# Two sets of probability tiles instead of one, and a new hand-written order of entries, in a four-layer cross-attention kernel

## The chip, the core and the metric

The kernel runs on one core of a Trainium2 chip. The metric is the device time of one execution in microseconds (us), lower is better; for the kernel before it is the median of three runs.

## What is computed

Four attention layers follow each other on a stream x of shape (4, 1024, 256). Layers 0 and 2 ("wide") have 16 heads of 64 and no norm; layers 1 and 3 ("narrow") have RMSNorm ahead of the query, 16 heads of 16 and 4 groups of keys. All four read keys and values from the same context of 154 tokens.

```
# wide layer (0 and 2); col_bias is -20 * (1 - mask) on two pairs of key columns
q = x @ Wq; k = ctx @ Wk; v = ctx @ Wv            # 16 heads of 64
probs = softmax(q k^T / 8 + col_bias)
x = (probs @ v) @ Wo + bo + x
# narrow layer (1 and 3)
xn = x * rsqrt(mean(x * x) + 1e-5) * norm_w
q = xn @ wq; k = ctx @ wk; v = ctx @ wv           # 16 query heads of 16, 4 key heads
x = x + (softmax(q k^T / 4) @ v) @ wo
```

## The kernel before

The program has three parts. `prepare` transposes the stream, makes keys and values for all layers and splits weights into a high and a low part. `run_layers`, where the change lies, does the attention. `store_outputs` transposes the stream back.

`run_layers` keeps the stream as two halves of 512 tokens for each of 4 batch elements, feature-major. One **window** w (0 to 7) is one batch element through one pair of layers; w is 0 to 3 for layers 0 and 1, 4 to 7 for layers 2 and 3. A window has four **chunks** of four **steps**: steps 0 to 3 are the wide layer on the first half (chunk 0), 4 to 7 the narrow layer on the second half *of the window before* (chunk 1; it is absent in window 0 and alone, with what is left of window 7, in window 8), 8 to 11 the wide layer on the second half (chunk 2), 12 to 15 the narrow layer on the first half (chunk 3). A step n does four heads. A chunk's result leaves its attention long before it is normalised and projected, so each window overlaps with its neighbours.

What every engine issues, and in which order, is one hand-written list, `ORDER`. Each engine walks the same list and issues its own part of each entry, so all five in-order queues (PE, DVE, ACT, POOL, SP) stand in the order of this list; semaphores do the rest. An entry with a "+" or "-" belongs to the next or the last window. The entries of a step n:

- `query n k`: six PE matmuls of x_hi, x_lo with the weights into a bank of `general`; ACT copies two halves to `q_pair` (L1041, L1042); DVE makes `q_aux` and the low part (L1182 to L1185).
- `max n k` (k 0 to 7): PE scores of 128 tokens into `general` (L1290 wide, L1294 narrow), DVE takes the row maxima into `tops` (L1195).
- `turn n`: PE transposes the maxima (L1301); ACT writes them negated into `q_aux` (L1064), four times for a wide step.
- `rest n`, `score n k`: PE puts scores of 128 keys x 512 tokens in one of two banks of `score_ps`; ACT takes the exponent (L1054), for `score` into the tile `probs`, for `rest` (the last 26 keys) into `probs_rest`.
- `value n k`: PE multiplies the probabilities with the values into `out_ps`, wide steps add the sums in `sum_ps`; ACT keeps the results in `kept` (L1076).

The entries of a chunk c: `sums` (ACT and SP send the softmax sums through memory in HBM so that DVE can invert them on 128 partitions), `inverse` (DVE, then SP stores the result and spreads a first part of it with DMAs), `scale c k` (POOL multiplies `kept`, L1151; SP spreads the next part only when this is done), `norm c k` (ACT copies `kept` to `a_hi`, L1090), `low c k` (DVE, `a_lo`), `output c k` (PE projection into `general`, DVE adds it to x). `squares`, `square` and `rate` are the RMS norm ahead of a narrow chunk (POOL takes the power, L1144), `early` and `split` load and split x for a wide chunk (POOL makes `x_lo`, L1139). `nkeys`, `wkeys` are DMAs on SP that load the next keys.

`general` has three banks, handed out in the order of the list to query, max, turn, output, square and rate. So the third such use after a query reuses its bank, and PE waits there until DVE has read the query.

With one tile `probs` of four heads, ACT's exponents of step n wait until PE has done the last value entry of step n-1, which still reads it:

```
before_w, before = back_step(it, n, 3 if what == "rest" else 1)
wait(act, pe_value.sem, pe_value.after(before_w, "value", before, 1))
```

Of the kernel before, what the change touches and what calls it, by code (L numbers as in the profile page):

```python
# [504 lines left out]
def tile_key(tile):  # L505
# [12 lines left out]
    rest 0, max 1 0, score 0 0, max 1 1, max 1 2, score 0 1, max 1 3, score 0 2, max 1 4, max 1 5,  # L518
        score 0 3, max 1 6, value 0 0, max 1 7, norm 2- 2, low 2- 2, query 2 0, turn 1, value 0 1,
        output 2- 2, norm 2- 3, max 2 0, low 2- 3, query 2 1,  # L520
    rest 1, score 1 0, output 2- 3, score 1 1, max 2 1, squares 1, score 1 2, max 2 2, max 2 3, value 1 0,
        max 2 4, max 2 5, square 1, sums 3-, score 1 3, max 2 6, max 2 7, query 3 0, query 3 1, turn 2,
        value 1 1, rate 1, max 3 0,
    rest 2, inverse 3-, max 3 1, max 3 2, max 3 3, early 2, score 2 0, max 3 4, score 2 1, scale 3- 0,
        max 3 5, max 3 6, score 2 2, max 3 7, score 2 3, query 4 0, turn 3, value 2 0, value 2 1, max 4 0,
        max 4 1, max 4 2,
    rest 3, max 4 3, max 4 4, max 4 5, score 3 0, max 4 6, score 3 1, max 4 7, max 5 0, norm 3- 0,
        score 3 2, max 5 1, score 3 3, low 3- 0, max 5 2, query 6 0, turn 4, scale 3- 1, value 3 0,
        max 5 3, value 3 1, max 5 4, sums 0, max 5 5, max 5 6,
    rest 4, score 4 0, max 5 7, output 3- 0, turn 5, max 6 0, score 4 1, max 6 1, max 6 2, score 4 2,  # L530
        max 6 3, max 6 4, score 4 3, max 6 5,
    rest 5, max 6 6, max 6 7, inverse 0, value 4 1, max 7 0, max 7 1, split 2, score 5 0, max 7 2,
        score 5 1, max 7 3, turn 6, norm 3- 1, max 7 4, score 5 2, max 7 5, score 5 3, max 7 6, max 7 7,
# [5 lines left out]
        max 9 0, max 9 1, norm 0 1,  # L539
    rest 8, low 0 1, max 9 2, max 9 3, query 9 1, score 8 0, sums 1, score 8 1, output 0 1, norm 0 2,  # L540
        value 8 0, max 9 4, score 8 2, max 9 5, max 9 6, score 8 3, max 9 7, nkeys 0 0, low 0 2,
        query 10 0, nkeys 0 1, turn 9, nkeys 0 2, value 8 1, output 0 2, max 10 0, norm 0 3, low 0 3,
        query 10 1,
    rest 9, score 9 0, output 0 3, score 9 1, max 10 1, max 10 2, squares 3, score 9 2, nkeys 0 3,
        max 10 3, value 9 0, max 10 4, max 10 5, square 3, score 9 3, max 10 6, max 10 7, query 11 0,
        query 11 1, turn 10, value 9 1, rate 3, inverse 1, max 11 0, max 11 1,
    rest 10, max 11 2, max 11 3, score 10 0, max 11 4, score 10 1, max 11 5, max 11 6, score 10 2,
        max 11 7, score 10 3, query 12 0, value 10 0, turn 11, scale 1 0, value 10 1, max 12 0, max 12 1,
        max 12 2,
    rest 11, max 12 3, score 11 0, max 12 4, max 12 5, score 11 1, max 12 6, max 12 7, score 11 2,  # L550
        max 13 0, score 11 3, max 13 1, max 13 2, norm 1 0, value 11 0, max 13 3, early 0+, low 1 0,
        max 13 4, query 14 0, turn 12, value 11 1, max 13 5, sums 2, scale 1 1,
    rest 12, wkeys 0+ 0, max 13 6, max 13 7, max 14 0, score 12 0, output 1 0, turn 13, score 12 1,
        max 14 1, score 12 2, max 14 2, max 14 3, max 14 4, score 12 3, norm 1 1, max 14 5, max 14 6,
    rest 13, inverse 2, value 12 1, low 1 1, split 0+, max 14 7, score 13 0, max 15 0, max 15 1,
        score 13 1, output 1 1, scale 2 0, wkeys 0+ 1, turn 14, score 13 2, score 13 3, max 15 2, max 15 3,
        query 0+ 0, wkeys 0+ 2,
    rest 14, value 13 1, max 15 4, max 15 5, wkeys 0+ 3, score 14 0, score 14 1, norm 2 0, max 15 6,
        scale 2 1, max 15 7, scale 2 2, max 0+ 0, score 14 2, max 0+ 1, turn 15, low 2 0, score 14 3,
        scale 2 3, max 0+ 2, query 0+ 1,  # L560
    rest 15, output 2 0, value 14 1, score 15 0, max 0+ 3, score 15 1, max 0+ 4, max 0+ 5, norm 2 1,
        score 15 2, score 15 3, max 0+ 6, max 0+ 7, low 2 1, query 1+ 0, turn 0+, query 1+ 1, value 15 1,
# [942 lines left out]
```

How the kernel before makes its waits and increments, by code:

```python
        def wait_piece_free(eng, i):  # L170
            j = i - SETS
            if j < 0:
                return
            if used(j):
                eng.wait_ge(s_mm, last_job[j] + 1)
            else:
                stored = sum(not used(k) for k in range(j))
                eng.wait_ge(s_wst[stored % 4], 32 * (stored // 4 + 1))
# [1 line left out]
        def store_job(sp, n):  # L181
            i, kind, what = jobs[n]
            p, stored = pieces[i][0], s_st[n % OUTS]
            sp.wait_ge(s_ev, n + 1)
            if kind in ("k", "nk"):
                m = P if kind == "k" else KVN * DN
                for name, buf in (("hi", kout_hi), ("hib", kout_hib), ("lob", kout_lob)):
# [16 lines left out]
        @block.vector  # L205
        def _(dve):
            for k in range(KCT):
                dve.wait_ge(s_ct, k + 1)
                for half, (a, z) in enumerate(((0, 512), (512, ALLK))):
                    bank = (k % 2) * 2 + half
                    nc.vector.tensor_copy(ctx_hi[:, k, a:z], ps[:, bank, 0:z - a]).then_inc(s_cs, 1)
                dve.wait_ge(s_cs, 4 * k + 2)
                for half, (a, z) in enumerate(((0, 512), (512, ALLK))):
                    bank = (k % 2) * 2 + half
                    nc.vector.tensor_tensor(ctx_lo[:, k, a:z], ps[:, bank, 0:z - a], ctx_hi[:, k, a:z], ALU.subtract).then_inc(s_cs, 1)
            def take_stream(x):
                dve.wait_ge(s_xt, x + 1)
                if x >= 2:
                    dve.wait_ge(s_xs[x % 2], 16 * (x // 2))
                for k in range(KC):
```

## Time and profile before

| | |
|---|---|
| median of 3 runs | 1842.65 us (1836.5 to 1844.34) |
| profiled execution: its own time | 1840.65 us |
| its span, first to last instruction | 1838.9 us |
| busy share of PE, DVE, ACT, POOL | 90%, 67%, 56%, 25% |
| mean granted TensorE clock | 0.954 |

The span has three parts: `prepare` up to 222 us, `run_layers` to 1810 us, `store_outputs` after that. A busy share counts an engine as busy while an instruction of it runs; PE's matmuls overlap, so the start-to-start distance of entries says more than their durations. In a timeline the number in brackets is how long the engine was idle before the row, and what released it.

### The profile page before, as it was taken

Reading aid. Unit: us, or ns where it says so; the run is one execution under the profiler, and the core shown is the slowest. Engines: PE = TensorE matmul, PEld = TensorE weight load, DVE = VectorE, ACT = ScalarE, POOL = GpSimd, SP = SyncE. Lnnn points to the kernel's source line nnn. Section 1 sums busy time; section 2 is a strip of 40 time slices with the busy share of each in tenths; the row PEclk is TensorE's granted clock in tenths of the full one; section 3 lists DMA queues with packets and bytes.
Section 4 is the critical chain, followed back from the end, with each engine's and each line's share of the span. In section 5 each row is a group of like instructions: output and inputs, shape, how many; then the busy total and the mean of one; then the engine's idle time right before and its main releaser. Section 6 shows DMA issues by size and latency. Waiting matters only on the chain. (4 is left out here: it accounts for less than half of the span.)

```text
span 1838.9 us, 29698 instructions
## 1 busy us (share of the span) xinstructions
PE 1658.9 (90%) x10732; PEld 898.9 (49%) x10732; DVE 1226.8 (67%) x2370; ACT 1023.5 (56%) x1729; POOL 462.2 (25%) x327
## 2 busy tenths in 40 slices
PE   5898587999999999999999998999999999998553
PEld 5787443444544554444544454545454545453322
DVE  4438564666868776778776866777877787776332
ACT  2111054676766676667666765676667666765131
POOL 4233302122322231223132322131313131312201
PEclk9889698999999999999999999999999999999786
DMA  8976362041215121513253225221513151212105
GB/s 271 317 259 231 115 151 49 24 92 37 75 36 120 30 76 34 117 32 77 68 121 89 67 44 109 52 80 33 106 43 78 35 105 44 78 35 63 29 20 200
DMA packets 177816, 167.39 MB, mean 91 GB/s; under 512 B 91649, under 2 KB 132989, under 8 KB 176136
## 3 DMA queue, kind: packets, MB, share of 16 engines
q1 hardware_dynamic: 175368, 155.01, 32.9%
...
q14 instruction: 57, 0.47, 0.1%
...
## 5 line engine op out<-in xcount | busy, mean ns | idle before, releaser
L1195 DVE TENSOR_REDUCE tops<-general 128x2 bf16<-128x308 f32 x1024 | 434.3, 472 | 107.7 <-PE general L1290 50.4
L1054 ACT ACTIVATE probs<-score_ps 128x512 f32<-128x512 f32 x512 | 299.3, 598 | 175.4 <-PE score_ps L1330 160.5
L1151 POOL TENSOR_TENSOR kept<-kept,inv_b 128x512 f32<-128x512 f32 x128 | 167.0, 1326 | 427.3 <-DMA inv_b<-scratch_inverses 427.3
L1182 DVE CAST q_aux<-q_pair 64x512 bf16<-64x512 f32 x160 | 81.3, 508 | 191.5 <-ACT q_pair L1042 190.6
L1064 ACT ACTIVATE q_aux<-general 4x512 bf16<-4x512 bf16 x320 | 187.5, 586 | 29.2 <-PE general L1301 23.6
L1041 ACT ACTIVATE q_pair<-general 64x512 fp32r<-64x512 f32 x160 | 94.6, 591 | 157.1 <-PE general L1275 156.0
L1139 POOL TENSOR_TENSOR x_lo<-xn,x_hi 128x1024 fp32r<-128x1024 f32 x32 | 75.8, 2369 | 328.2 <-ACT x_hi L1022 184.4
L1290 PE MATMUL general<-w_top,q_aux 128*128 128x154 bf16 x1024 | 130.9, 234 | 27.7 <-DVE q_pair L1185 16.9
L1228 DVE TENSOR_TENSOR x<-general,x 128x512 f32<-128x512 f32 x160 | 106.8, 689 | 69.3 <-PE general L1389 68.2
L1090 ACT ACTIVATE a_hi<-kept 128x512 fp32r<-128x512 f32 x160 | 93.6, 624 | 103.1 <-PE general L1389 41.3
L1208 DVE TENSOR_TENSOR a_lo<-kept,a_hi 128x512 fp32r<-128x512 f32 x160 | 121.7, 793 | 39.4 <-ACT a_hi L1090 38.8
L1294 PE MATMUL general<-n_top,q_aux 128*128 128x308 bf16 x512 | 124.5, 302 | 23.5 <-DVE q_pair L1185 16.5
L1076 ACT ACTIVATE kept<-out_ps 128x512 f32<-128x512 f32 x192 | 104.3, 595 | 68.8 <-PE sum_ps L1359 50.0
L1290 PEld LDWEIGHTS general<-w_top,q_aux 128*128 128x128 bf16 x1024 | 79.3, 99 | 120.4 <-issue 63.0
L1345 PE MATMUL out_ps<-probs,w_val 128*64 128x512 f32 x512 | 136.1, 616 | 0.0
L1151 POOL TENSOR_TENSOR kept<-kept,inv_n 128x512 f32<-128x512 f32 x64 | 83.6, 1327 | 193.6 <-DMA inv_n<-scratch_inverses 193.6
L1275 PE MATMUL general<-x_hi,wq_hi 128*128 128x512 f32 x256 | 115.1, 450 | 18.7 <-POOL x_lo L1139 18.6
L1329 PE MATMUL score_ps<-q_pair,n_pair 128*128 128x512 f32 x256 | 125.5, 504 | 0.7 <-ACT probs L1054 0.6
L1329 PE MATMUL score_ps<-q_pair,w_pair 128*128 128x512 f32 x256 | 122.2, 481 | 0.3
L1389 PE MATMUL general<-a_hi,wo_hi 128*128 128x512 f32 x256 | 112.3, 439 | 10.0 <-DVE a_lo L1208 8.0
L1184 DVE TENSOR_TENSOR q_pair<-general,q_pair 64x512 fp32r<-64x512 f32 x160 | 109.4, 684 | 5.0
L1185 DVE TENSOR_TENSOR q_pair<-general,q_pair 64x512 fp32r<-64x512 f32 x160 | 110.9, 693 | 2.2
...
## 6 DMA issues: line engine op xcount, KB each, us to landing
inv_b<-scratch_inverses SPq DMA_DIRECT2D x128, 256.0 KB, 4.8
...
inv_n<-scratch_inverses SPq DMA_DIRECT2D x256, 32.0 KB, 1.8
...
```

The costliest lines, as they stand in the source:

```text
L1054: nc.scalar.activation(dst, score_ps[:, number % 2, :], ACT.Exp, scale=scale).then_inc(act_exp.sem, 1)
L1064: last = nc.scalar.activation(q_aux[a:a + 4, half_of(n), slot(n), j, :], ps[0:4].bitcast(BF16)[:, 0:TOK], ACT.Copy, scale=-1.0)
L1151: last = nc.gpsimd.tensor_tensor(tiles[i], tiles[i], (inv_b, inv_n)[n % 2][:, i, :], ALU.mult)
L1185: last = nc.vector.tensor_tensor(q_pair[0:64, s, j + 1, :], ps[64:P], q_pair[64:P, s, j + 1, :], ALU.subtract)
L1195: last = nc.vector.tensor_reduce(tops[:, n % 2, sub, 2 * pair:2 * pair + 2], src, AX_X, ALU.max)
L1208: last = nc.vector.tensor_tensor(a_lo[:, i, :], kept[:, place(tile), :], a_hi[:, i, :], ALU.subtract)
L1275: last = nc.tensor.matmul(ps, l, r, start=(i == 0), stop=(i == len(pairs) - 1))
L1290: last = nc.tensor.matmul(ps[:, i * KEYS:(i + 1) * KEYS], q[:, 2 * pair + i, sub], w_top[:, 4 * (n % 4) + 2 * pair + i, :], start=True, st ...
L1294: last = nc.tensor.matmul(ps[:, 0:2 * KEYS], q[:, n % 2, sub], n_top[:, h:h + 2, :].rearrange("p h k -> p (h k)"), start=True, stop=True)
L1329: nc.tensor.matmul(ps, keys[0], q_pair[:, s, unit, :], start=True, stop=False)
L1345: last = nc.tensor.matmul(out_ps[64 * i:64 * i + 64, k, :], w_val[:, h * DW:(h + 1) * DW], probs[:, 2 * k + i, :], start=True, stop=False, ...
L1389: last = nc.tensor.matmul(ps, l, r, start=(i == 0), stop=(i == len(pairs) - 1))
```

## The change

`probs` gets two sets of four tiles, chosen by n % 2, and the exponents of a step wait for the values of two steps back. And `ORDER` is replaced. The new list has the same entries in another order. It is two lines shorter, so line numbers after it fall by 2.

```diff
-        probs = sb("probs", [P, 4, TOK])
+        probs = sb("probs", [P, 2, 4, TOK])
...
-                    before_w, before = back_step(it, n, 3 if what == "rest" else 1)
+                    before_w, before = back_step(it, n, 3 if what == "rest" else 2)
...
-                        dst = probs[:, k, :]
+                        dst = probs[:, n % 2, k, :]
...
-    rest 5, max 6 6, max 6 7, inverse 0, value 4 1, max 7 0, max 7 1, split 2, score 5 0, max 7 2,
...
-        scale 0 0, low 3- 1, query 8 0, turn 7, query 8 1,
-    rest 6, value 5 1, score 6 0, score 6 1, output 3- 1, score 6 2, scale 0 1, max 8 0, scale 0 2,
-        score 6 3, max 8 1,
-    rest 7, norm 0 0, max 8 2, value 6 1, score 7 0, max 8 3, score 7 1, max 8 4, max 8 5, max 8 6,
-        score 7 2, max 8 7, score 7 3, low 0 0, query 9 0, turn 8, value 7 1, output 0 0, scale 0 3,
...
+    rest 6, scale 0 0, max 7 6, max 7 7, score 6 0, query 8 0, score 6 1, norm 0 0, scale 0 1, low 0 0,
+        turn 7, query 8 1, value 5 1, score 6 2, score 6 3, output 0 0,
+    rest 7, max 8 0, max 8 1, score 7 0, max 8 2, max 8 3, score 7 1, max 8 4, max 8 5, norm 0 1,
...
```

(The matmuls of `value` read `probs[:, n % 2, ...]` in the same way.)

Three places show what the list now does to the queues.

ACT in window 0, from the copies of chunk 0's last values to the exponents of step 8 (`a_hi` is `norm 0 k`, `q_pair` a query's copies, `q_aux` `turn 8`). Before:

```order
72 L1076 ACTIVATE kept<-out_ps 128x512 x2
73 L1082 ACTIVATE wide_sums<-sum_ps 128x512
74 L1022 ACTIVATE x_hi<-xn 128x1024
75 L1041 ACTIVATE q_pair<-general 64x512
76 L1042 ACTIVATE q_pair<-general 64x512
77 L1041 ACTIVATE q_pair<-general 64x512
78 L1042 ACTIVATE q_pair<-general 64x512
79 L1090 ACTIVATE a_hi<-kept 128x512 x2
80 L1041 ACTIVATE q_pair<-general 64x512
81 L1042 ACTIVATE q_pair<-general 64x512
82 L1064 ACTIVATE q_aux<-general 4x512 x4
```

And now:

```order
75 L1020 ACTIVATE x_hi<-xn 128x1024
76 L1039 ACTIVATE q_pair<-general 64x512
77 L1040 ACTIVATE q_pair<-general 64x512
78 L1088 ACTIVATE a_hi<-kept 128x512 x2
79 L1039 ACTIVATE q_pair<-general 64x512
80 L1040 ACTIVATE q_pair<-general 64x512
81 L1088 ACTIVATE a_hi<-kept 128x512 x2
82 L1039 ACTIVATE q_pair<-general 64x512
83 L1040 ACTIVATE q_pair<-general 64x512
84 L1062 ACTIVATE q_aux<-general 4x512 x4
```

`norm 0 0` has moved ahead of the copies of `query 8 1`, and `norm 0 1` ahead of those of `query 9 0` and of `turn 8`.

PE at the same place: before, the 16 matmuls of `max 8 0` to `max 8 7`, `query 9 0` and `turn 8` stand between `query 8 1` and `output 0 0` (its first rows are the last two).

```order
948 L1275 MATMUL general<-x_hi,wq_lo 128x512
949 L1290 MATMUL general<-w_top,q_aux 128x154 x16
950 L1275 MATMUL general<-x_hi,wq_hi 128x512
...
956 L1301 MATMUL general<-ident_bf,tops 4x128 x4
957 L1389 MATMUL general<-a_hi,wo_hi 128x512
958 L1389 MATMUL general<-a_lo,wo_hi 128x512
```

Now `output 0 0` follows `query 8 1` directly, and the maxima come after it:

```order
945 L1273 MATMUL general<-x_lo,wq_hi 128x512
946 L1273 MATMUL general<-x_hi,wq_lo 128x512
947 L1387 MATMUL general<-a_hi,wo_hi 128x512
...
958 L1387 MATMUL general<-a_hi,wo_lo 128x512
959 L1288 MATMUL general<-w_top,q_aux 128x154 x16
```

The last place is POOL in window 1, from chunk 0's scalings (`inv_b`) to the `x_lo` that `query 12 0` needs. Before:

```order
65 L1151 TENSOR_TENSOR kept<-kept,inv_b 128x512 x8
66 L1144 TENSOR_TENSOR rate<-meansq,power 128x4
67 L1139 TENSOR_TENSOR x_lo<-xn,x_hi 128x1024
68 L1151 TENSOR_TENSOR kept<-kept,inv_n 128x512 x2
69 L1155 TENSOR_TENSOR kept<-kept 128x512
```

And now:

```order
65 L1149 TENSOR_TENSOR kept<-kept,inv_b 128x512 x8
66 L1149 TENSOR_TENSOR kept<-kept,inv_n 128x512 x2
67 L1153 TENSOR_TENSOR kept<-kept 128x512
68 L1142 TENSOR_TENSOR rate<-meansq,power 128x4
69 L1137 TENSOR_TENSOR x_lo<-xn,x_hi 128x1024
```

`scale 1 0` has moved ahead of the power of `square 3`. On SP, the store and spread that it waits for (`inverse 1`) have moved from behind all 53 loads of `nkeys` to behind 27 of them, and the remaining 26 now come after it.

## Rows read from the trace of the kernel before

**Rows 1.** 420 to 1600 us: length, busy PE, PEld, DVE, ACT, POOL, clock, DMA.

```profile
420.00:1600.00 1180.00, 1146.42 (x7770) 578.30 (x7768) 879.59 (x1666) 782.54 (x1344) 305.52 (x216) 1.00 0.30 68
```

**Rows 2.** Waits of PE, 420 to 1600 us: total us, times, longest.

```profile
PE general L1294 <- DVE q_pair L1185: 10.8, 10, 1.6
PE general L1290 <- DVE q_pair L1185: 10.0, 16, 1.1
```

**Rows 3.** Waits of ACT, 420 to 1600 us, the longest in total.

```profile
ACT probs L1054 <- PE score_ps L1330: 129.1, 135, 3.1
```

**Rows 4.** Timeline of PE in window 0: start, us, line, form, [idle before].

```profile
293.88 0.79 PE L1275 MATMUL general<-x_hi,wq_hi 128*128 128x512 f32 x1 [5.20 <-POOL x_lo L1139]
...
299.17 0.39 PE L1290 MATMUL general<-w_top,q_aux 128*128 128x154 bf16 x2
...
308.78 0.79 PE L1389 MATMUL general<-a_hi,wo_hi 128*128 128x512 f32 x1
...
313.81 1.07 PE L1318 MATMUL score_ps<-q_pair,w_rest 128*32 128x512 f32 x8
```

**Rows 5.** Timeline of ACT in window 0.

```profile
304.54 1.15 ACT L1090 ACTIVATE a_hi<-kept 128x512 fp32r<-128x512 f32 x2 [3.93 <-POOL kept L1151]
308.37 0.59 ACT L1041 ACTIVATE q_pair<-general 64x512 fp32r<-64x512 f32 x1 [2.68 <-PE general L1275]
...
309.59 2.38 ACT L1064 ACTIVATE q_aux<-general 4x512 bf16<-4x512 bf16 x4
```

**Rows 6.** Timeline of DVE in window 0: eight maxima, then `low 0 0`.

```profile
302.94 3.18 DVE L1195 TENSOR_REDUCE tops<-general 128x2 bf16<-128x308 f32 x8
306.15 1.29 DVE L1208 TENSOR_TENSOR a_lo<-kept,a_hi 128x512 fp32r<-128x512 f32 x2
```

**Rows 7.** Timeline of POOL: `scale 0 1`, window 0; `x_lo` and `scale 1 0`, window 4.

```profile
310.33 2.52 POOL L1151 TENSOR_TENSOR kept<-kept,inv_b 128x512 f32<-128x512 f32 x2 [5.82 <-DMA inv_b<-scratch_inverses]
...
1092.28 2.37 POOL L1139 TENSOR_TENSOR x_lo<-xn,x_hi 128x1024 fp32r<-128x1024 f32 x1 [9.33 <-ACT x_hi L1035]
1098.66 2.51 POOL L1151 TENSOR_TENSOR kept<-kept,inv_n 128x512 f32<-128x512 f32 x2 [4.02 <-DMA inv_n<-scratch_inverses]
1101.25 1.28 POOL L1155 TENSOR_TENSOR kept<-kept 128x512 f32<-128x512 f32 x1
```

**Rows 8.** Timeline of PE: window 1 after `query 14 0`; window 4, `output 0 0`, `rate 3`, `query 12 0`.

```profile
553.94 0.43 PE L1294 MATMUL general<-n_top,q_aux 128*128 128x308 bf16 x2 [1.19 <-DVE q_pair L1185]
...
1049.90 0.51 PE L1389 MATMUL general<-a_hi,wo_hi 128*128 128x512 f32 x1
...
1052.89 0.45 PE L1290 MATMUL general<-w_top,q_aux 128*128 128x154 bf16 x4
...
1088.64 0.65 PE L1403 MATMUL general<-ident,rate 128*128 128x128 f32 x4
...
1090.30 1.06 PE L1318 MATMUL score_ps<-q_pair,w_rest 128*32 128x512 f32 x8
...
1092.06 0.47 PE L1329 MATMUL score_ps<-q_pair,w_pair 128*128 128x512 f32 x1
...
1094.90 0.47 PE L1275 MATMUL general<-x_hi,nq_hi 128*128 128x512 f32 x1
...
1096.47 1.08 PE L1345 MATMUL out_ps<-probs,w_val 128*64 128x512 f32 x4
```

**Rows 9.** Timeline of SP's DMA issues, window 4: chunk 1's sums, 53 `nkeys` loads, `inverse 1`.

```profile
1056.96 1.15 SPq L932 DMA_DIRECT2D scratch_sums<-kept  x2
...
1062.72 0.43 SPq L855 DMA_DIRECT2D n_pair<-scratch_nk_hi  x1
...
1089.46 0.40 SPq L855 DMA_DIRECT2D n_val_rest<-scratch_nv_rest  x1
1091.60 0.34 SPq L943 DMA_DIRECT2D scratch_inverses<-inv  x1
1093.08 13.02 SPq L917 DMA_DIRECT2D inv_n<-scratch_inverses  x16
```

More of the change, by code:

```diff
@@ L517 @@
 ORDER = """
[L518 to L529, printed above, removed]
+    rest 0, max 1 0, score 0 0, max 1 1, max 1 2, score 0 1, max 1 3, max 1 4, score 0 2, max 1 5,
+        score 0 3, norm 2- 2, max 1 6, max 1 7, low 2- 2, value 0 0, turn 1, query 2 0, query 2 1,
@@ new lines @@
+    rest 1, score 1 0, output 2- 2, norm 2- 3, value 0 1, low 2- 3, max 2 0, max 2 1, sums 3-, score 1 1,
+        output 2- 3, max 2 2, max 2 3, value 1 0, squares 1, max 2 4, score 1 2, max 2 5, score 1 3,
+        max 2 6, square 1, inverse 3-, max 2 7, query 3 0, query 3 1, turn 2, value 1 1, rate 1, max 3 0,
+        max 3 1, scale 3- 0,
+    rest 2, max 3 2, score 2 0, max 3 3, max 3 4, max 3 5, score 2 1, max 3 6, max 3 7, score 2 2,
+        score 2 3, query 4 0, turn 3, value 2 0, norm 3- 0, value 2 1, max 4 0, max 4 1, max 4 2,
@@ L530 @@
+    rest 3, max 4 3, max 4 4, scale 3- 1, max 4 5, score 3 0, max 4 6, score 3 1, max 4 7, early 2,
+        max 5 0, score 3 2, low 3- 0, max 5 1, score 3 3, max 5 2, query 6 0, value 3 0, turn 4, max 5 3,
+        value 3 1, max 5 4, max 5 5, max 5 6, sums 0,
     rest 4, score 4 0, max 5 7, output 3- 0, turn 5, max 6 0, score 4 1, max 6 1, max 6 2, score 4 2,
         max 6 3, max 6 4, score 4 3, max 6 5,
-    rest 5, max 6 6, max 6 7, inverse 0, value 4 1, max 7 0, max 7 1, split 2, score 5 0, max 7 2,
-        score 5 1, max 7 3, turn 6, norm 3- 1, max 7 4, score 5 2, max 7 5, score 5 3, max 7 6, max 7 7,
-        scale 0 0, low 3- 1, query 8 0, turn 7, query 8 1,
@@ L535 @@
-    rest 6, value 5 1, score 6 0, score 6 1, output 3- 1, score 6 2, scale 0 1, max 8 0, scale 0 2,
-        score 6 3, max 8 1,
-    rest 7, norm 0 0, max 8 2, value 6 1, score 7 0, max 8 3, score 7 1, max 8 4, max 8 5, max 8 6,
-        score 7 2, max 8 7, score 7 3, low 0 0, query 9 0, turn 8, value 7 1, output 0 0, scale 0 3,
[L539 to L562, printed above, removed]
+    rest 5, inverse 0, max 6 6, max 6 7, norm 3- 1, score 5 0, max 7 0, split 2, value 4 1, max 7 1,
+        max 7 2, score 5 1, turn 6, score 5 2, low 3- 1, max 7 3, max 7 4, score 5 3, max 7 5, output 3- 1,
@@ new lines @@
+    rest 6, scale 0 0, max 7 6, max 7 7, score 6 0, query 8 0, score 6 1, norm 0 0, scale 0 1, low 0 0,
+        turn 7, query 8 1, value 5 1, score 6 2, score 6 3, output 0 0,
+    rest 7, max 8 0, max 8 1, score 7 0, max 8 2, max 8 3, score 7 1, max 8 4, max 8 5, norm 0 1,
+        score 7 2, score 7 3, max 8 6, max 8 7, low 0 1, query 9 0, turn 8, query 9 1, value 6 1,
+        value 7 1,
+    rest 8, sums 1, output 0 1, scale 0 2, score 8 0, nkeys 0 0, max 9 0, score 8 1, nkeys 0 1, norm 0 2,
+        max 9 1, max 9 2, score 8 2, max 9 3, max 9 4, score 8 3, max 9 5, value 8 0, inverse 1, max 9 6,
+        max 9 7, nkeys 0 2, scale 0 3, low 0 2, query 10 0, query 10 1, turn 9, value 8 1, nkeys 0 3,
+        output 0 2, scale 1 0, max 10 0, norm 0 3, max 10 1,
@@ new lines @@
+    rest 9, low 0 3, score 9 0, max 10 2, max 10 3, max 10 4, score 9 1, score 9 2, output 0 3, max 10 5,
+        max 10 6, value 9 0, squares 3, score 9 3, max 10 7, query 11 0, query 11 1, turn 10, value 9 1,
+        square 3,
+    rest 10, score 10 0, max 11 0, max 11 1, rate 3, score 10 1, max 11 2, max 11 3, max 11 4, max 11 5,
+        score 10 2, max 11 6, norm 1 0, max 11 7, score 10 3, low 1 0, value 10 0, turn 11, query 12 0,
+        scale 1 1, value 10 1, early 0+,
+    rest 11, max 12 0, max 12 1, max 12 2, score 11 0, max 12 3, score 11 1, max 12 4, max 12 5,
+        score 11 2, max 12 6, score 11 3, max 12 7, max 13 0, value 11 0, max 13 1, max 13 2, query 14 0,
+        split 0+, turn 12, value 11 1, max 13 3, max 13 4, sums 2, max 13 5,
@@ new lines @@
+    rest 12, max 13 6, score 12 0, max 13 7, output 1 0, turn 13, score 12 1, max 14 0, wkeys 0+ 0,
+        score 12 2, max 14 1, max 14 2, max 14 3, score 12 3, max 14 4,
+    rest 13, max 14 5, max 14 6, inverse 2, score 13 0, max 14 7, max 15 0, value 12 1, max 15 1, max 15 2,
+        norm 1 1, score 13 1, turn 14, score 13 2, low 1 1, max 15 3, max 15 4, score 13 3, output 1 1,
+        query 0+ 0,
+    rest 14, scale 2 0, score 14 0, value 13 1, score 14 1, norm 2 0, wkeys 0+ 1, max 15 5, wkeys 0+ 2,
+        max 15 6, max 15 7, score 14 2, wkeys 0+ 3, scale 2 1, max 0+ 0, max 0+ 1, max 0+ 2, turn 15,
+        low 2 0, scale 2 2, score 14 3, max 0+ 3, query 0+ 1,
@@ L563 @@
+    rest 15, output 2 0, score 15 0, score 15 1, norm 2 1, value 14 1, max 0+ 4, max 0+ 5, score 15 2,
+        scale 2 3, max 0+ 6, score 15 3, max 0+ 7, low 2 1, query 1+ 0, turn 0+, query 1+ 1, value 15 1,
         output 2 1
@@ L1344, in do @@
                             h = 4 * g + 2 * k + i
-                            last = nc.tensor.matmul(out_ps[64 * i:64 * i + 64, k, :], w_val[:, h * DW:(h + 1) * DW], probs[:, 2 * k + i, :],
+                            last = nc.tensor.matmul(out_ps[64 * i:64 * i + 64, k, :], w_val[:, h * DW:(h + 1) * DW], probs[:, n % 2, 2 * k + i, :],
                                                     start=True, stop=False, skip_group_check=True)
@@ L1364, in do @@
                             at = 32 * block_of(n, j)
-                            last = nc.tensor.matmul(out[at:at + 32], n_val[:, g, :], probs[:, j, :],
+                            last = nc.tensor.matmul(out[at:at + 32], n_val[:, g, :], probs[:, n % 2, j, :],
                                                     start=True, stop=False, skip_group_check=True)
```

2 lines of the change are left out of this document (1 added, 1 removed).

## Prediction

> **What bounds the kernel now.** I read the span in windows first, then who waits for whom, then the timelines of single engines. Between 420 and 1600 us, where a whole window repeats, TensorE is busy 1146.42 of 1180 us at the full granted clock (1.00, so 2.4 GHz) [rows 1]. DVE, at 879.59, and ACT, at 782.54, have a quarter and a third of the time free. So this stage is bound by PE. Its work cannot change: the list holds the same entries. The whole of PE's idle time there is 33.6 us. `run_layers` has eight windows of about 186 us, so the idle time is 5.3 us in each. That is the most a new order can give back in a window.
>
> What is PE idle for? The two largest waits, 20.8 us of the 33.6, are for DVE's `q_pair` [rows 2]: a `max` wants a bank of `general` from which DVE has not yet read a query. They have nothing to do with `probs`. ACT's largest wait at the exponents is for the scores from PE, 129.1 us in 135 pieces [rows 3]. Values do not appear as what the exponents wait for. So the wait that the second set of tiles loosens is worth nothing by itself in the order of before. What it can bring, it brings through the list.
>
> **The change part by part.**
>
> *Second set of tiles, wait of two steps back.* No instruction is added. A wait that was met when ACT came to it stays met. Price: 0, and no gain in itself.
>
> *The list in window 0.* Here the new order costs time. Window 0 has no chunk 1, so after chunk 0's last values PE goes straight on to chunk 2's first queries, while the chain of sums, inverse and `scale 0 0` runs beside it. Before, PE does both halves of `query 8`, from 293.88 to 299.17 us, then eight maxima, `query 9 0` and `turn 8`, and comes to `output 0 0` at 308.78 [rows 4]. ACT begins `norm 0 0` at 304.54, when POOL is done, after 3.93 us of waiting [rows 5], and DVE's `low 0 0` takes 1.29 us [rows 6]. Nothing in that chain gets faster. Now `output 0 0` stands right behind `query 8 1`. It can start at 304.54 + 1.15 + 1.29, about 307.1, so PE has nothing to do from 299.2 on: 7.9 us. The output takes 3.0 us at full clock (1049.90 to 1052.89) [rows 8]. At the half clock it would take 12 x 0.43, 5.1 us, the distance in which the twelve matmuls of `query 8` follow each other (293.88 to 299.17, 0.44 each) [rows 4]. I take the half clock, since those came after an idle stretch of 5.20 us [rows 4]: the output ends at 312.2.
>
> The Trainium skill, in TensorE: Matmul & The Clock Gate, What's actually happening, says that the throttled clock is the default and that activity releases it. By that rule the output runs at 1.2 GHz, as in the row; if it did not hold, the sum would be 2 us less.
>
> Behind it: DVE adds the second half (half of the 1.29 us that `low` takes for two such tiles, 0.7), then takes eight maxima in 3.18 us [rows 6], to 316.1. `query 9 0` ends on PE near 316.9. ACT copies it (2 x 0.59) and writes `turn 8` (2.38) [rows 5]: 320.5. Only then can `rest 8` start, which started at 313.81 before [rows 4]. Some of this is not lost: `query 9 1` (1.57, from 1094.90 to 1096.47 [rows 8]) is already done by then, and two maxima (0.2 each on PE) are not. Loss: 320.5 - 313.8 - 1.2 = 5.5 us. With the full clock it is 3.5. If PE stops once more before `output 0 1`, whose `scale 0 1` ends at 312.85 [rows 7] and whose `low` stands behind the maxima on DVE, it is 8. What follows is bound by PE again, so the loss stays.
>
> *The list in windows 1 to 7.* Three places get tighter.
> - After `query 14 0`, the third use of a bank was `max 13 6`, where PE stood idle for 1.19 us [rows 8]. It is now `max 13 4`, and `rest 12` no longer lies between, two matmuls of 512 columns at the 0.26 us in which those of a query follow each other (1.57 / 6): +0.5 us.
> - `rate 3` to `query 12 0` took 6.3 us of PE time (1088.64 to 1094.90) [rows 8], and `x_lo` was ready at 1092.28 + 2.37 = 1094.65 [rows 7]: 6.0 us are needed. Now `rest 10`, `score 10 0` and two maxima go ahead of the rate (1.8 from 1090.30 to 1092.06, plus 0.4 for the score) and `value 10 0` (1.08) and `turn 11` (0.3, an estimate by its four short matmuls) come between: 6.3 - 2.2 + 1.4 = 5.5 us, so 0.5 us short.
> - SP and POOL carry chunk 1's inverse much earlier, and POOL's power for `rate 3` stands behind it. Count from the end of `value 7 1`, 1049.90, which is where `output 0 0` starts [rows 8]. The sums were issued 7.1 us later, held up by a spread that now comes after them; without it I estimate 2 (ACT's two copies into `kept` at 0.6 each, and the wait for them). The first `nkeys` load came 5.8 us after the sums (1056.96, 1062.72) [rows 9]; with a spread in between, 6.2 (the spread takes the place of two other loads in the row). Then 27 loads at 0.51 (53 of them from 1062.72 to 1089.46): 13.9. From the store of the inverse (1091.60) to the end of `scale 1 0` (1101.25 + 1.28) it is 10.9 us [rows 7, 9]. Sum: 33.0 us. The point at which POOL must be free is the end of `square 3`. `query 12 0` started at 45.0; `output 0 0` (3.0) and `query 9 1` (1.6) now come before the mark, `value 10 0` and `turn 11` (1.4) behind it: 41.8. Off that go the 6.3 and the 1.4 from `rate 3` to the query, which leaves 34.1. So it is met by about 1 us. The other 26 loads end at 2 + 6.2 + 13.9 + 5 (inverse, half of 13.02 less a wait [rows 9]) + 13.3 = 40.4 against 41.8, met as well, with landing by about nothing. I put 0 to 1.5 us on it and take 0.
>
> Against these +1.0 us stand gains that I can name only by kind: more work now stands between the queries 8, 9 and 11 and the reuse of their banks, in both halves, which goes at the 3.3 us per window that PE waits for `q_pair` [rows 2]. That is at most 5.3 us, at least 0. I take 1.0, so a window comes out even, with ends of -3 and +3, as the places that I can name differ by 0.5 us each and not by whole waits.
>
> *The end.* Windows 7 and 8 hang on the same chains in the same order; 0.
>
> **Sum.** 0 + 5.5 + 7 x 0 = +5.5 us. On the profiled execution's own time of 1840.65 that is 1846.2; its time lies 2.0 under the median of the three runs, so against 1842.65 I say 1848.
>
> **The rivals.**
> - *Only the start costs (forecast), 1848 us.* Chance 0.45, with the steady windows between -2 and +0.5 us each: 1834 to 1852.
> - *The list closes PE's idle time, faster.* If half of the 5.3 us per window goes, that is 7 x 2.65 = 18.6, less 5.5 at the start: 1842.65 - 13 = 1830. For it: the waits on `q_pair` are spread over 26 places, which a better order can fill. Against it: it must bring 2.1 us per window (14.7 in all) before it shows as over 0.5%, and the two tightest places are as tight as before. Chance 0.25.
> - *SP's chain arrives late, slower.* One mechanism: `scale 1 0` stands ahead of the power on POOL, behind 27 loads on SP. It decides from a delay of 1.1 us on. If it is 3 us late (27 loads at 0.62 us and not 0.51), PE waits 2 us at `rate 3`, 7 times: 14, and with 5.5 that makes 1842.65 + 19.5 = 1862. The Trainium skill, in TensorE: Matmul & The Clock Gate, Architectural detail: the array is 16x 32x32, calls the queues of ScalarE, VectorE and GpSimd strictly in order; the row in which ACT stood 3.93 us for POOL and began the query's copies only after `norm` agrees, and it is what makes this rival possible. Chance 0.30.
>
> **How the numbers follow.** A run of this kernel can tell about 0.5%, 9.2 us, from no change. The forecast at +5.5 lies inside it, so: faster 0.25, same 0.45, slower 0.30. Each rival has half of its chance beyond its own time (1830 and 1862), so a range of 1828 to 1864 leaves out a little over 0.1 on either side; the forecast's own range is 1834 to 1852.
>
> **What would show it.** In the changed kernel's profile: PE idle for some 7 to 8 us just ahead of the first `output 0 0` matmul, released by DVE's `a_lo`, and `rest 8` of window 0 near 320 us; ACT's exponents still waiting for PE alone; PE busy between 420 and 1600 us within 20 us of 1146; POOL's power for `rate 3` directly after DVE's `meansq` and not after a late `scale 1 0`. It is wrong if PE is busy over 1165 us there (faster), or if PE waits for POOL's `rate` in each window (slower), or if window 0 reaches `rest 8` before 316 us.

## The result and the profile after

The changed kernel takes 1858.8 us (median of 4 runs, 1853.86 to 1863.55) against 1840.24 us for the kernel before (4 runs on the same chip, 1836.5 to 1844.34). The ratio is 1.010, with a 95% interval of 1.0062 to 1.0138: slower by about 18.6 us, 1%. The execution profiled took 1860.87 us, with a span of 1859.0. The helper lines of `run_layers` now stand two lines higher than before (L1206 is `a_lo`, L1193 `tops`, L1137 `x_lo`, L1387 `output`).

The changed kernel by stretches, with the columns of [rows 1] (length, busy PE, PEld, DVE, ACT, POOL, granted clock, DMA share, GB/s):

```profile
222.00:330.00 108.00, 80.15 (x480) 41.19 (x480) 54.98 (x109) 49.85 (x86) 17.84 (x21) 0.84 0.38 93
...
420.00:1600.00 1180.00, 1136.41 (x7694) 575.42 (x7692) 868.79 (x1636) 768.24 (x1322) 304.76 (x214) 0.99 0.28 67
```

The first of them in the kernel before:

```profile
222.00:330.00 108.00, 86.54 (x530) 42.89 (x531) 58.43 (x137) 54.50 (x93) 19.98 (x25) 0.86 0.41 95
```

Between 420 and 1600 us PE is busy 1136.41 of 1180 us where it was 1146.42, and does 7694 matmuls where it did 7770, 1% fewer [rows 1]. Windows still follow each other on PE, so this is where most of the loss is.

What PE waits for in the same stretch (total us, times, longest), against [rows 2]:

```profile
PE general L1387 <- DVE tops L1193: 9.4, 6, 1.6
PE general L1387 <- DVE q_pair L1183: 6.6, 15, 1.4
PE general L1288 <- DVE xn L1237: 5.4, 6, 1.1
PE general L1292 <- DVE q_pair L1183: 5.2, 3, 1.8
PE general L1288 <- DVE q_pair L1183: 5.2, 8, 0.7
```

The waits for `q_pair` of [rows 2], 20.8 us at maxima, are down to 10.4 there, with 6.6 more at outputs. Two groups are new, each with one wait in each of six windows: an output that wants a bank whose maximum DVE has not yet taken (9.4), and a maximum that wants the bank of the rate, which DVE has not read into `xn` (5.4).

ACT's largest waits, against [rows 3]. The exponents still wait for scores, not for values:

```profile
ACT q_pair L1039 <- PE general L1273: 96.7, 83, 2.9
ACT probs L1052 <- PE score_ps L1328: 68.2, 134, 2.9
```

**Window 0**, PE, against [rows 4]: the start of `query 8 0`, `output 0 0`, `query 9 0` and `rest 8`.

```profile
291.66 0.79 PE L1273 MATMUL general<-x_hi,wq_hi 128*128 128x512 f32 x1 [5.20 <-POOL x_lo L1137]
...
304.63 0.77 PE L1387 MATMUL general<-a_hi,wo_hi 128*128 128x512 f32 x1 [7.64 <-issue]
305.20 0.63 PE L1387 MATMUL general<-a_lo,wo_hi 128*128 128x512 f32 x1
305.63 0.63 PE L1387 MATMUL general<-a_hi,wo_lo 128*128 128x512 f32 x1
...
313.25 0.50 PE L1273 MATMUL general<-x_hi,wq_hi 128*128 128x512 f32 x1
...
319.54 1.07 PE L1316 MATMUL score_ps<-q_pair,w_rest 128*32 128x512 f32 x8 [1.23 <-ACT q_aux L1062]
```

PE stands 7.64 us ahead of the output. The release is shown as "issue", but DVE's `a_lo` ends at the time that PE starts, and what ACT waits for ahead of it is POOL, as in [rows 5, 6]:

```profile
302.06 1.15 ACT L1088 ACTIVATE a_hi<-kept 128x512 fp32r<-128x512 f32 x2 [6.24 <-POOL kept L1149]
```
```profile
303.24 1.29 DVE L1206 TENSOR_TENSOR a_lo<-kept,a_hi 128x512 fp32r<-128x512 f32 x2 [5.11 <-ACT a_hi L1088]
```

The output's matmuls then follow each other at 0.43 us, the half clock (0.50 is granted from 304.63 to 309.80). From `query 8 0` to `rest 8` it is 27.9 us, where it was 19.9 [rows 4].

**The later windows.** I set the start of each exponent of ACT in the two traces side by side and took the lag at `rest 4`, `rest 8`, `rest 12` and `rest 0`. Over windows 1 to 7 the changed kernel loses 16.4 us from step 4 to 8 and 6.2 from 8 to 12, and wins 7.4 from step 12 over to the next step 4. (One `query 9 1` per window, about 1.2 us net of two maxima, has moved from the second stretch to the first, so the stalls are nearer 8 and 15.)

The loss from step 4 to 8 is alike in all windows, 1.7 to 2.7 us. That from 8 to 12 is not: windows 2, 3 and 4 lose 1.4, 1.7 and 1.9 us, the other four 0.1 to 0.6. In those three, and in no other, the clock falls to its half level behind `square 3`, though PE has not stopped. This is PE's `square 3` in window 4, and then the 10 us ahead of the fall and the stretch that follows, in the columns of [rows 1]:

```profile
1103.74 1.95 PE L1394 MATMUL general<-ones,xn 128*128 128x1 f32 x16
```
```profile
1095.40:1105.64 10.24, 10.24 (x85) 5.59 (x84) 7.12 (x12) 7.45 (x12) 3.81 (x3) 1.00 0.18 31
1105.64:1109.05 3.41, 3.41 (x16) 0.91 (x16) 0.22 (x2) 0.60 (x1) 1.02 (x1) 0.50 0.11 11
```

Half of such a stretch is lost, 1.7 us, so 5.1 us in the three windows together. The kernel before has none between steps 8 and 12. In the new list `square 3` stands right behind `value 9 1` and ahead of `rest 10`; in the old one six entries lie between `square 3` and `value 9 1`. Over windows 1 to 7 the traces of the six lists with this new order have 20 such stretches in 42 windows, those of the six with the old order none. No experiment moved `square 3`, so that its new place is the reason is not shown.

Of single places where PE stands idle, three stand out: 1.6 us ahead of `output 3- 1` in every window, 1.1 ahead of `max 11 4` in six of seven, 0.6 inside `output 0 2` in every window. This is the first of them in window 4, on PE:

```profile
1045.94 0.29 PE L1292 MATMUL general<-n_top,q_aux 128*128 128x308 bf16 x1
1047.79 0.48 PE L1387 MATMUL general<-a_hi,no_hi 128*128 128x512 f32 x1 [1.56 <-DVE tops L1193]
```

On DVE, in the same microseconds:

```profile
1042.29 0.55 DVE L1200 RECIPROCAL inv<-spread_sums 128x64 f32<-128x64 f32 x1 [0.55 <-DMA spread_sums<-scratch_sums]
1042.76 1.95 DVE L1193 TENSOR_REDUCE tops<-general 128x2 bf16<-128x308 f32 x5
1044.63 2.63 DVE L1206 TENSOR_TENSOR a_lo<-kept,a_hi 128x512 fp32r<-128x512 f32 x1
1047.18 1.23 DVE L1193 TENSOR_REDUCE tops<-general 128x2 bf16<-128x308 f32 x3
```

And on POOL:

```profile
1044.35 2.36 POOL L1137 TENSOR_TENSOR x_lo<-xn,x_hi 128x1024 fp32r<-128x1024 f32 x1 [12.48 <-ACT x_hi L1020]
```

One `a_lo` takes 2.63 us here, beside POOL's `x_lo`. With POOL quiet the same instruction takes 0.68; in the kernel before it stood some 1.3 us behind the end of `x_lo`:

```profile
1032.75 0.68 DVE L1208 TENSOR_TENSOR a_lo<-kept,a_hi 128x512 fp32r<-128x512 f32 x1
```
```profile
1029.04 2.37 POOL L1139 TENSOR_TENSOR x_lo<-xn,x_hi 128x1024 fp32r<-128x1024 f32 x1 [7.11 <-ACT x_hi L1022]
```

The maxima behind it come 2 us late, and PE waits for their banks. The profile draws the delay as busy time of DVE and not as a wait, so that only the duration gives it away.

### The profile page after: what moved, and what is told of

It reads as the page before. It is cut to its first block and busy times, and to the rows that moved or that the text cites. A ratio compares the mean times of both kernels' runs of the same rounds, so it can differ in the third digit from the quotient of the medians.

```text
span 1859.0 us, 29690 instructions
## 1 busy us (share of the span) xinstructions
PE 1662.8 (89%) x10732; PEld 904.0 (49%) x10732; DVE 1230.6 (66%) x2370; ACT 1020.6 (55%) x1729; POOL 464.2 (25%) x327
## 5 line engine op out<-in xcount | busy, mean ns | idle before, releaser
L1193 DVE TENSOR_REDUCE tops<-general 128x2 bf16<-128x308 f32 x1024 | 428.5, 469 | 84.6 <-PE general L1288 49.0
L1180 DVE CAST q_aux<-q_pair 64x512 bf16<-64x512 f32 x160 | 90.1, 563 | 222.0 <-ACT q_pair L1040 220.9
L1206 DVE TENSOR_TENSOR a_lo<-kept,a_hi 128x512 fp32r<-128x512 f32 x160 | 129.9, 845 | 44.4 <-ACT a_hi L1088 43.8
L1137 POOL TENSOR_TENSOR x_lo<-xn,x_hi 128x1024 fp32r<-128x1024 f32 x32 | 75.6, 2362 | 323.5 <-ACT x_hi L1020 222.5
L1288 PE MATMUL general<-w_top,q_aux 128*128 128x154 bf16 x1024 | 126.3, 234 | 24.9 <-DVE q_pair L1183 8.3
L1387 PE MATMUL general<-a_hi,wo_hi 128*128 128x512 f32 x256 | 113.9, 445 | 24.0 <-DVE a_lo L1206 8.6
L1273 PE MATMUL general<-x_hi,wq_hi 128*128 128x512 f32 x256 | 113.7, 444 | 18.7 <-POOL x_lo L1137 18.6
L1052 ACT ACTIVATE probs_rest<-score_ps 128x512 f32<-128x512 f32 x128 | 76.7, 599 | 88.2 <-PE score_ps L1319 43.4
L1182 DVE TENSOR_TENSOR q_pair<-general,q_pair 64x512 fp32r<-64x512 f32 x160 | 109.5, 684 | 5.0
```

The costliest lines, as they stand in the source:

```text
L1052: nc.scalar.activation(dst, score_ps[:, number % 2, :], ACT.Exp, scale=scale).then_inc(act_exp.sem, 1)
L1182: nc.vector.tensor_tensor(q_pair[64:P, s, j, :], ps[0:64], q_pair[0:64, s, j, :], ALU.subtract)
L1193: last = nc.vector.tensor_reduce(tops[:, n % 2, sub, 2 * pair:2 * pair + 2], src, AX_X, ALU.max)
L1206: last = nc.vector.tensor_tensor(a_lo[:, i, :], kept[:, place(tile), :], a_hi[:, i, :], ALU.subtract)
L1273: last = nc.tensor.matmul(ps, l, r, start=(i == 0), stop=(i == len(pairs) - 1))
L1288: last = nc.tensor.matmul(ps[:, i * KEYS:(i + 1) * KEYS], q[:, 2 * pair + i, sub], w_top[:, 4 * (n % 4) + 2 * pair + i, :], start=True, st ...
```

## The experiments

Theory A, formed from these traces: the tiles and the wait cost nothing; the loss is the stall in window 0 (about 7 us) and, in each later window, places where DVE is late for a bank, above all where an operation of DVE falls under one of POOL. Its rivals: the tiles themselves cost; the stalls belong to the places and not to the overlap; a stall is given back later.

**Tiles alone.** The kernel before's list in the changed code.

```
- ORDER of the changed kernel
+ ORDER of the kernel before   (two sets of probs, wait of two steps back kept)
```

> The two sets of probability tiles and the wait of two steps back, with the list of the kernel before. Theory A (the whole loss of about 18.6 us is in the list; tiles and wait cost and bring nothing): 1840 us, within 4 us of the kernel before, ratio 0.998 to 1.002, and the waits of PE as before (about 33 us idle between 420 and 1600 us). Rival (the tiles themselves cost something, for example because the exponents run further ahead of the values and take ACT's time from the query copies): some of the 18.6 us stays, 1846 us or more, and the slots of PE's idle time move to q_pair or a_hi.

Measured: 1841.87 us (12 runs), ratio 1.0005 (0.9985 to 1.0025). The rival is refuted: with the old list, the second set and the looser wait are worth nothing either way that 0.2% would show.

**Old start, new start.** `plan()` takes one list for the first window and the other from there on.

```
-        entries += [... for what, n, k, turn in WINDOW if present(r + turn, what, n)]
+        entries += [... for what, n, k, turn in (FIRST if r < 1 else WINDOW) if present(...)]
```

> The changed kernel, with the list of before for the entries of the first window (and what leads into it) and the new list from window 1 on. Theory A (the loss has two parts, about 7 us where window 0 waits for output 0 0 and about 2.3 us in each later window, less some 1.5 at the end): 1859 - 7 = 1852 us, ratio to before 1.005 to 1.008. Rival 1 (the stall in window 0 is given back later, as a later window would have waited anyway): 1857 to 1860, as the changed kernel. Rival 2 (the first window is all of it and the lag of later windows grows out of it): 1840 to 1844.

Measured: 1852.49 us, ratio 1.0053 (1.0034 to 1.0072).

> The counterpart: the new list for the first window alone, the list of before from window 1 on. Theory A: 1840 + 7 = 1847 us, ratio 1.003 to 1.005, with PE idle for 7 to 9 us ahead of the first output 0 0 and no growth of the lag after window 0. Rival 1 (the stall is given back): 1840 to 1842. Rival 2 (later windows lose because of the start): 1850 or more.

Measured: 1847.13 us, ratio 1.0030 (1.0018 to 1.0043).

The start is worth 6.3 us taken out and 5.7 put in. It is not given back, and the later windows lose on their own.

**`low 3- 1` early.**

```
-    rest 5, inverse 0, max 6 6, max 6 7, norm 3- 1, score 5 0, max 7 0, split 2, value 4 1, max 7 1,
-        max 7 2, score 5 1, turn 6, score 5 2, low 3- 1, max 7 3, max 7 4, score 5 3, max 7 5, output 3- 1,
+    rest 5, inverse 0, max 6 6, max 6 7, norm 3- 1, low 3- 1, score 5 0, max 7 0, split 2, value 4 1,
+        max 7 1, max 7 2, score 5 1, turn 6, score 5 2, max 7 3, max 7 4, score 5 3, max 7 5, output 3- 1,
```

> The changed kernel with one entry moved: low 3- 1 (DVE's subtraction a_lo, SBUF operands only) stands right behind norm 3- 1, ahead of score 5 0, max 7 0, split 2 and value 4 1, so that it is done before POOL begins x_lo. In the changed kernel it ran beside POOL's x_lo and took 2.63 us where a free one takes 0.68, and PE then stood for about 1.8 us ahead of output 3- 1 in each window. Theory A (the overlap with POOL is what makes DVE late): that a_lo takes 0.7 to 1.3 us, PE's gap at output 3- 1 is gone or under 0.3 us, and 7 windows give back 10 to 13 us: 1846 to 1849 us, ratio 1.003 to 1.005. Rival (the gap belongs to the place of output 3- 1, three maxima behind the bank of which DVE is late anyway): the gap stays over 1 us per window and the time is 1856 to 1860.

Measured: 1852.71 us, ratio 1.0049 (1.0028 to 1.0070), so 6 us back by the times and 9 by the ratios (1.010 and 1.0049), where 10 to 13 were expected. DVE, POOL and PE in window 4:

```profile
1037.39 0.68 DVE L1205 TENSOR_TENSOR a_lo<-kept,a_hi 128x512 fp32r<-128x512 f32 x1
```
```profile
1038.68 2.37 POOL L1136 TENSOR_TENSOR x_lo<-xn,x_hi 128x1024 fp32r<-128x1024 f32 x1 [12.52 <-ACT x_hi L1019]
```
```profile
1040.25 0.29 PE L1291 MATMUL general<-n_top,q_aux 128*128 128x308 bf16 x1
1040.48 0.47 PE L1386 MATMUL general<-a_hi,no_hi 128*128 128x512 f32 x1
```

The operation is back at 0.68 and PE goes from the maximum to the output without a stop. By ACT's exponents the loss from step 4 to 8 falls from 16.4 to 6.8 us, which is the size I expected; from 8 to 12 it grows from 6.2 to 9.3. So the mechanism held, and a third of what it frees is lost again further on: there is one more stretch at the half clock (windows 1, 2, 5 and 7 have one each and lose 8.0 of the 9.3 us), and PE's waits for `q_pair` and `xn` between 420 and 1600 us grow from 22.4 to 24.3 us.

**`split 2` late.** The same overlap undone from the other side.

```
-    ..., score 5 0, max 7 0, split 2, value 4 1, ..., score 5 2, low 3- 1, max 7 3, ...
+    ..., score 5 0, max 7 0, value 4 1, ..., score 5 2, low 3- 1, split 2, max 7 3, ...
```

> The changed kernel with split 2 (ACT's x_hi and POOL's x_lo) moved behind low 3- 1, which keeps its own place among DVE's maxima. This tells the overlap from the place. Theory A (a_lo is slow since POOL's x_lo runs beside it): a_lo takes 0.68 us, PE's 1.8 us ahead of output 3- 1 shrink to under 0.5, and the time falls about as with low 3- 1 moved ahead, by 5 to 9 us: 1850 to 1854, unless x_lo now ends after PE wants it for query 8 0 (PE then waits there for POOL, up to 1 us per window). Rival (the place behind three maxima makes it late, not POOL): the gap stays at 1.5 us or more and the time at 1857 to 1861.

Measured: 1855.07 us, ratio 1.0058 (1.0036 to 1.0080), 1 us above what was expected. `a_lo` keeps its place on DVE and is fast, and PE's wait ahead of the output is gone; in its place PE waits for the late `x_lo`. DVE and PE in window 4, and this group of PE's waits between 420 and 1600 us:

```profile
1042.50 0.68 DVE L1205 TENSOR_TENSOR a_lo<-kept,a_hi 128x512 fp32r<-128x512 f32 x1
```
```profile
1043.81 0.29 PE L1291 MATMUL general<-n_top,q_aux 128*128 128x308 bf16 x1
1044.04 0.47 PE L1386 MATMUL general<-a_hi,no_hi 128*128 128x512 f32 x1
...
1047.59 0.50 PE L1272 MATMUL general<-x_hi,wq_hi 128*128 128x512 f32 x1 [0.73 <-POOL x_lo L1136]
```
```profile
PE general L1272 <- POOL x_lo L1136: 4.4, 6, 0.7
```

So it is POOL's operation beside it, and not its place among the maxima, that makes `a_lo` late. The gain in time alone (3.7 us) would not have shown that; the rows do.

**Three repairs at once.** Old start, `low 3- 1` early, and `score 10 2` ahead of `max 11 4`.

```
-    rest 10, ..., rate 3, score 10 1, max 11 2, max 11 3, max 11 4, max 11 5, score 10 2, ...
+    rest 10, ..., rate 3, score 10 1, max 11 2, max 11 3, score 10 2, max 11 4, max 11 5, ...
```

> Three repairs of the changed kernel at once: the old list for the first window, low 3- 1 early, and score 10 2 moved ahead of max 11 4, so that PE has 0.57 us more to do before it needs the bank of rate 3 (the gap there was 1.1 us in each window). Theory A (additive): 1859 - 6.5 (old start alone) - 6 (low early alone) - 7 x 0.5 (score) = 1843 us, ratio 0.999 to 1.003. Rival (the repairs overlap, since each only uncovers the next wait): 1848 or more.

Measured: 1842.61 us, ratio 1.0008 (0.9990 to 1.0025). PE's waits for `xn`, 5.4 us in the changed kernel, are halved, as a cover of 0.57 in front of 1.1 should do:

```profile
PE general L1337 <- DVE xn L1286: 2.8, 5, 0.6
```

The three together bring back the time of the kernel before, as their sum said. The move of `score 10 2` was not run alone, and the repaired list is still 0.45% slower than the mixed one that follows, so the new order of the middle rows still costs something.

**New rows outside, new rows in the middle.** The lists hold the same entries on either side of a cut at `rest 4` and at `rest 12` (but for `split 0+`), so they can be crossed.

```
rest 0 to 3 and 12 to 15 of the new list, rest 4 to 11 of the old one     (new outer)
rest 0 to 3 and 12 to 15 of the old list, rest 4 to 11 of the new one     (new middle)
```

> Two tile sets and a mixed list: rows rest 12 to rest 3 of the new list, rows rest 4 to rest 11 of the old one (the sets of entries on either side of the two cuts are equal but for split 0+, which stands behind inverse 2). By ACT's exponents of rest 4, 8, 12 and 0 the changed kernel falls behind the kernel before in the stretches 4 to 12 (16.4 and 6.2 us over windows 1 to 7, and 7.9 in window 0) and gains 7.4 us in the stretches 12 to 4. Theory A (the stretches add up on their own): the losses of 4 to 12 vanish and the gain stays, 1841 - 7 = 1834 us; 1829 if the two runs with the old list, which lost 11.4 and 4.5 us in these stretches against the profiled execution of before, are the rule for the old list. Ratio 0.992 to 0.997. Rival (the gain from 12 to 4 is only the other side of the loss, since a window that comes late finds its chains and loads done): 1840 to 1843.

Measured: 1837.44 us (12 runs), ratio 0.9963 (0.9945 to 0.9981): faster than both kernels, by 0.4% against the one before. The time lies between theory A (1834) and its rival (1840 to 1843), the ratio within theory A's.

> The counterpart: old rows rest 12 to rest 3, new rows rest 4 to rest 11. Theory A (stretches add up): 1841 + 7.9 + 16.4 + 6.2 = 1872 us, ratio 1.013 to 1.018. Rival (what is lost from 4 to 12 is won back from 12 to 4 whatever the list there): as the changed kernel, 1856 to 1861, ratio 1.008 to 1.011.

Measured: 1860.76 us, ratio 1.0103 (1.0079 to 1.0126).

All four have two tile sets, in ratios to the kernel before:

| | old middle | new middle |
|---|---|---|
| old outer | 1.0005 | 1.0103 |
| new outer | 0.9963 | 1.0100 |

The new middle costs about 1.0% or 1.4%. The new outer rows bring 0.4% beside the old middle and nothing that can be told beside the new one. Here my sum failed: I added stretches as if they were independent and came to 1872 us for the new middle, 11 too many. The rival, that a window which comes late finds its chains done and wins part of the loss back, fits that row: with the new middle the exponents gain 8.3 us from step 12 to 4 with the *old* outer rows too, about what the changed kernel gains with the new ones (7.4). But the new outer rows gain 7.2 beside the old middle as well, where there is little to win back. Each of these figures compares one execution with one.

**The mixed list with one set.** The new outer list in the code of the kernel before.

```
-        probs = sb("probs", [P, 2, 4, TOK])
+        probs = sb("probs", [P, 4, TOK])
-                    before_w, before = back_step(it, n, 3 if what == "rest" else 2)
+                    before_w, before = back_step(it, n, 3 if what == "rest" else 1)
```

> The mixed list of the run before (new outer rows, old middle rows) with one set of probability tiles and the wait of one step back. Theory A (this list never lets the scores run a whole step ahead of the values, so neither the second set nor the looser wait is used): the same time as with two sets, 1835 to 1840 us, ratio 0.994 to 0.999. Rival (the looser wait is where the gain of the mixed list comes from): back to 1841 or more, ratio 0.999 to 1.003, with exponents waiting for value entries.

Measured: 1861.41 us, ratio 1.0117 (1.0089 to 1.0144), 1.5% above the same list with two sets. My theory missed this wholly, and the rival named only part of it. In the new rows `score 1 0` stands ahead of `output 2- 2` and `value 0 1`; in the old ones `value 0 1` comes first. ACT in window 4 with one set, and with two:

```profile
988.74 0.60 ACT L1051 ACTIVATE probs_rest<-score_ps 128x512 f32<-128x512 f32 x1
994.78 0.60 ACT L1051 ACTIVATE probs<-score_ps 128x512 f32<-128x512 f32 x1 [5.44 <-PE sum_ps L1356]
995.27 1.14 ACT L1087 ACTIVATE a_hi<-kept 128x512 fp32r<-128x512 f32 x2
```
```profile
973.95 0.60 ACT L1051 ACTIVATE probs_rest<-score_ps 128x512 f32<-128x512 f32 x1
974.44 0.59 ACT L1051 ACTIVATE probs<-score_ps 128x512 f32<-128x512 f32 x1
976.82 1.15 ACT L1087 ACTIVATE a_hi<-kept 128x512 fp32r<-128x512 f32 x2 [1.79 <-PE general L1386]
```

With one set the exponent waits 5.44 us for `value 0 1`, and `norm 2- 3`, which nothing else holds, waits behind it on ACT's in-order queue. PE pays at `output 2- 3`, once per window:

```profile
997.79 0.50 PE L1386 MATMUL general<-a_hi,wo_hi 128*128 128x512 f32 x1 [2.33 <-DVE a_lo L1205]
```
```profile
PE general L1386 <- DVE a_lo L1205: 16.3, 7, 2.3
```

By the exponents this list loses 23.8 us more than with two sets from step 0 to 4 of windows 1 to 7. The waits make 16.3 of them. In windows 1, 2, 6 and 7 a stretch of 3.4 us at the half clock follows behind the wait, which is 6.8 us more in all.

So the second set is worth nothing to the old list and 24 us to this one (28 by the ratios): it is what allows the order. The new middle asks for it even more: in row 7 all four scores stand ahead of `value 6 1`. With one set, PE would by the list have to do `score 7 2` before ACT could empty a bank for it; that was not tried.

**An overlap put in on purpose.** The mixed list, with `low 3- 1` under `x_lo`, for which `norm 3- 1` has to move ahead too, and `output 3- 1` left far behind.

```
-    ..., value 4 1, max 7 0, max 7 1, split 2, score 5 0, max 7 2, score 5 1, max 7 3, turn 6, norm 3- 1,
-        ..., max 7 7, scale 0 0, low 3- 1, query 8 0, ...
+    ..., value 4 1, max 7 0, max 7 1, norm 3- 1, split 2, score 5 0, max 7 2, score 5 1, low 3- 1, max 7 3,
+        turn 6, ..., max 7 7, scale 0 0, query 8 0, ...
```

> The mixed list with two sets, and one overlap put in on purpose: norm 3- 1 moves ahead of split 2 and low 3- 1 to behind score 5 1, so that DVE's a_lo falls under POOL's x_lo (POOL runs it 2.36 us from about the time of max 7 0); output 3- 1 keeps its place in rest 6, far behind. Theory A (the operation of DVE is held while POOL's runs, and the maxima behind it come late): a_lo takes 1.8 to 2.7 us and not 0.68, and PE waits 1 to 1.8 us more for the maxima of step 7 in each window, 7 to 13 us in all: 1844 to 1850 us, ratio 1.001 to 1.005. Rival (a slow a_lo costs only where output 3- 1 stands right behind it): a_lo as slow, but PE's wait under 0.4 us and the time 1836 to 1839.

Measured: 1848.01 us, ratio 1.0050 (1.0031 to 1.0069), against 0.9963 without the overlap. DVE, POOL and PE in window 4, and PE's waits between 420 and 1600 us:

```profile
1030.77 2.38 DVE L1205 TENSOR_TENSOR a_lo<-kept,a_hi 128x512 fp32r<-128x512 f32 x1
```
```profile
1030.25 2.36 POOL L1136 TENSOR_TENSOR x_lo<-xn,x_hi 128x1024 fp32r<-128x1024 f32 x1 [12.09 <-ACT x_hi L1019]
```
```profile
1033.60 0.30 PE L1291 MATMUL general<-n_top,q_aux 128*128 128x308 bf16 x1 [1.71 <-DVE tops L1192]
```
```profile
PE general L1291 <- DVE tops L1192: 11.9, 7, 1.7
```

Nobody waits for this `a_lo`. What costs is that the maxima are queued behind it: 1.7 us in each of seven windows, 11.9 in all. The rival is refuted.

## Why the prediction was right or wrong

The forecast was 1848 us, and 1858.8 was measured: 11 us more, inside the wide range of 1828 to 1864 but outside the forecast's own of 1834 to 1852. The wide range reached so far up only for the rival of SP's chain, which did not happen, so that it holds the result is luck. And a ratio of 1.010 is past the 0.5% within which the forecast saw no change.

*Second set of tiles, 0 by itself.* Right: with the old list the ratio is 1.0005. "What it can bring, it brings through the list" held too, in a size that I had not looked for (1.5% on the mixed list).

*Window 0, 5.5 us.* The mechanism was right in each link: PE idle for 7.64 us (7.9 said), the output at the half clock, `rest 8` at 319.54 (320.5 said). The term was mis-sized by about 1 (and 304.54 + 1.15 + 1.29 is 307.0, not 307.1): everything in this execution stands 2.2 us earlier (`query 8 0` at 291.66), so from there to `rest 8` it is 27.9 us where I had 26.6. Part of the excess is `query 9 0`, which waits for DVE's eight maxima and runs at the half clock from its third matmul on (0.50 is granted from 313.75 to 317.16). Experiments priced the start at 5.7 and 6.3 us.

By the Trainium skill's rule (TensorE: Matmul & The Clock Gate, What's actually happening), the output had to run at the slow clock after the idle stretch; the trace agrees, at a granted clock of 0.50 and 0.43 us a matmul.

*Windows 1 to 7, "a window comes out even".* This is the step that failed, and it is most of the loss. By the exponents a window costs 2.2 us more, 15 in seven, where the sum has 0. That lies inside my ends of -3 and +3, but outside the -2 to +0.5 of the forecast's own range. Of its terms:

- `query 14 0`'s bank, +0.5: wrong in sign. `max 13 4` starts 0.17 us late, and its counterpart before, the place after `rest 12`, was 0.93 late on average over the windows.
- `rate 3` to `query 12 0`, +0.5: PE never waits there for `x_lo`. The cost sits one bank further: `max 11 4` is the third use after `rate 3` and waits 1.06 us for `xn`. I followed the banks of the queries and not that of the rate.
- The chain of SP and POOL, met by 1 us: met by far more. POOL is done with `scale 1 0` 4.72 us before it takes the power, which follows `meansq` at once:

```profile
1097.36 2.53 POOL L1149 TENSOR_TENSOR kept<-kept,inv_n 128x512 f32<-128x512 f32 x2 [13.95 <-DMA inv_n<-scratch_inverses]
1099.97 1.27 POOL L1153 TENSOR_TENSOR kept<-kept 128x512 f32<-128x512 f32 x1
1105.97 1.02 POOL L1142 TENSOR_TENSOR rate<-meansq,power 128x4 f32<-128x4 f32 x1 [4.72 <-DVE meansq L1230]
```

- What I did not price at all: durations that change with what runs beside them. I took `a_lo` at 1.29 us for two, wherever it would stand. Under `x_lo` one takes 2.63, and this place alone makes PE wait 1.6 us in each window, 11 in seven, of which removing it gave back 6 to 9.
- Nor did I price the clock outside window 0. I read 1.00 between 420 and 1600 us and took it as given; the changed kernel falls to the half clock behind `square 3` in three windows, 5.1 us.
- The gains, 1.0 us a window: the stretch from step 12 to 4 gained 7.4 us in seven windows, near that size, but a crossed list showed the same gain with the old rows there (8.3). Beside the old middle, the new outer rows do bring 0.4%.

*The rivals.* "SP's chain arrives late" gave 1862 us, close to what was measured, by a mechanism that did not happen: a right number for a wrong reason. "The list closes PE's idle time" did not come about in the changed kernel, though half of its list does it: the mixed list is at 0.9963.

*The signs.* All those that I named for the forecast are there: 7 to 8 us of idle, `rest 8` near 320, exponents waiting for PE, PE busy within 20 us of 1146, POOL's power right behind `meansq`. Yet the kernel is 1% slower. A band of 20 us around PE's busy time was as wide as the effect, and could tell nothing.
